# A bidirectional state-space layer with an expert attention layer: two table sets made one, norms moved to ScalarE, and one token tile in four read out by ScalarE and TensorE

## The chip, the cores and the metric

The kernel runs on one core of one Trainium2 chip. The engines are called by their short names: PE (TensorE), DVE (VectorE), ACT (ScalarE), POOL (GpSimd) and SP (SyncE, which only issues transfers). The metric is device time in microseconds (us) of one execution; lower is better.

## The reference

The input is `x` of 8 batches x 1024 tokens x 256 channels. Per batch: a layer norm with a modulation, a second layer norm, and a forward and a backward state-space scan over the tokens, each with 512 inner channels and 16 states. Then follow a gated sum, a third layer norm, and attention whose q, k, v and output projections are mixed from 16 experts by a routing weight per token.

```python
u = silu(causal_conv(u, 4 taps) + convb)          # per direction, 512 channels
dt = softplus(dtr @ Wdt + bdt);  A = -exp(Alog)
h = exp(dt * A) * h + (dt * u) * B_t               # state: 512 channels x 16
y_t = sum_n h[:, n] * C_t[n]  + u * D
y = y * silu(z);  out = y @ Wout
...
x = x + ga * (h + y_fwd + flip(y_bwd))
q, k, v = sum_e rw[:, e] * (h2 @ W[e])             # 16 experts
x = x + gb * (softmax(q k^T) v mixed by rw) @ Wo
```

## The kernel before

Every batch is cut into 4 units `s` (forward and backward, each in two halves of 512 tokens). A unit has 16 states `n` and four channel blocks `j` of 128, and so 64 slots; a batch has 256 slots and the kernel 2048. Channels lie on the partitions, tokens along the row.

In slot `r` the engines do the following core work, in this order on each engine:

- ACT writes the decay `dec = exp(dt * aneg)` of slot r+1, 128x512, into one of two PSUM banks (`dec`, DRING = 2). It first waits until the scan of slot r-1 has read that bank.
- POOL writes the scan's input `binp = dub * brow` of slot r+2 into a ring of four.
- DVE scans slot r (`TENSOR_TENSOR_SCAN`, L1576) into `hst`, and then reads out slot r-5 (`read_out`, L1556).
- PE turns slot r-4 (`turn`, L1038). In `turn` and `read_out` the four slots of a state no longer stand for channel blocks but for the four token tiles `t` of the half: four transposes bring `hst` of token tile t, all 512 channels, into a PSUM bank `hT` with tokens on the partitions. DVE's read-out multiplies it by `C` (`ct`, one number per token) and adds it to `acc`.

`turn` has a ring of three banks (HRING = 3): `turn(q)` waits for the last scan of its state and for `read_out(q-3)`. The other banks are two for `dec` and three (`side`) for everything else.

All other work is cut into pieces that are put behind the core work of a slot by a table written into the kernel (`TABLE`, one list per engine and 256 slots; `U:3.1` is piece 1 of stage U of unit 3; `-` and `+` mean the batch before and after). Each engine runs its list strictly in order. U and Z are input projections, Va and V the four convolution taps (matmuls by diagonal matrices), W the term `u * D` that starts `acc`, X, C, D the small projections for B, C and dt, yT and yo the output projection, `q` the expert projections, S to FO the attention. `normalise` (L1392) on DVE is the last step of each of the three layer norms per batch. ACT does softplus as Abs and Relu (stage D), then Exp over 128x2048 (`se`) and, in a later slot, Ln over 128x2048 (`sn`); `sl` and `zs` are Silu over 128x2048. Since Exp, Ln and Silu lie in different table sets as compiled, ACT loads a table before each of them and before the next decay.

The lines around the read-out are:

```python
first = carry[:, j, n:n + 1] if half else 0.0
dve.tensor_tensor_scan(hst[:, i % 2, j, :], dec[r % DRING][:], binp[:, r % RING, :], first,
                       ALU.mult, ALU.add).then_inc(s_scan, 1)
if not (seg == "first" and r < READ):
    read_out(b, r - READ)
```

Of the kernel before, what the change touches and what calls it, by code (L numbers as in the profile page):

```python
# [14 lines left out]
ALU = mybir.AluOpType  # L15
# [23 lines left out]
EPS = 1e-5  # L39
BIG = 1e30  # L40
RING = 4
DRING = 2
HRING = 3
# [6 lines left out]
READ = 5  # L50
BLEAD = 1
# [14 lines left out]
def banks_of(stage, k):  # L66
# [29 lines left out]
 0|  / W:0.1 / W:0.2 / W:0.3 yT:3.0-  # L96
 1| yT:3.1- / yo:3.0- / yT:3.2- yo:3.1- /
 2| yo:3.2- / yT:3.3- Va:1.0 / yo:3.3- / V:1.0
 3|  /  /  / Z:0.0 Z:0.1
 4|  / l_T.0- /  / Z:0.2 l_T.1-  # L100
 5| U:1.2 /  / Va:1.1 / l_T.2- l_T.3- V:1.1
 6|  / Va:1.2 /  / l_lg-
 7| U:1.3 V:1.2 q.0- /  / Va:1.3 V:1.3 /
 8| q.1- q.2- /  / W:1.0 / Xa:1
 9| X:1 / D:1.0 / U:2.0 D:1.1 / D:1.2
10| W:1.1 / q.3- / D:1.3 / q.4-
11|  / q.5- q.6- / Z:0.3 /
12|  / q.7- / U:2.1 q.8- C:1 /
13|  / q.9- W:1.2 / q.10- q.11- / q.12-
14| q.13- q.14- /  / q.15- /  # L110
15|  /  /  /
16| q.16- /  /  / q.17- W:1.3
17| q.18- /  / yT:0.0 q.19- / q.20- yo:0.0 Va:2.0
18| yT:0.1 / V:2.0 /  / q.21- U:2.2 q.22-
19|  / q.23- /  / q.24-
20| Va:2.2 / Va:2.1 /  / V:2.1
21| V:2.2 / q.25- /  / q.26- U:2.3
22| yT:0.2 /  / q.27- yo:0.1 Va:2.3 /
23| V:2.3 q.28- /  / q.29- q.30- /
24| q.31- q.32- /  / q.33- q.34- Xa:2 / X:2  # L120
25|  / D:2.0 /  / q.35- D:2.1 U:3.0
26| yo:0.2 /  / q.36- q.37- / D:2.2 q.38- D:2.3
27| yT:0.3 /  / q.39- q.40- / q.41- q.42-
28| q.43- / Z:1.0 / q.44- / yo:0.3
29|  / q.45- / Z:1.1 W:2.0 / Z:1.2
30| C:2 / W:2.1 / q.46- / q.47- Z:1.3
31| W:2.2 / q.48- /  / q.49- q.50-
32| q.51- /  / q.52- q.53- / W:2.3 q.54-
33| q.55- Va:3.0 / yT:1.0 / q.56- / V:3.0
34|  / yo:1.0 q.57- yT:1.1 /  /  # L130
35| yo:1.1 /  / yT:1.2 U:3.1 / q.58-
36| q.59- q.60- / U:3.2 /  / q.61- q.62- q.63-
37| a_T.0- a_T.1- / a_T.2- a_T.3- / S.0- / yT:1.3
38| Z:2.0 / PT.0- PV.0- / Z:2.1 OT.0- /
39| S.1- FOa.0- FO.0- / PT.1- / Va:3.1 / S.2- V:3.1 PV.1-
40| Va:3.2 / V:3.2 OT.1- / yo:1.2 / FOa.1-
41| FO.1- PT.2- U:3.3 / S.3- PV.2- / Va:3.3 OT.2- / V:3.3
42| FOa.2- / FO.2- / PT.3- W:3.0 / PV.3- S.4-
43|  / Xa:3 X:3 /  / D:3.0
44| OT.3- D:3.1 /  / D:3.2 / D:3.3 FOa.3-  # L140
45| FO.3- PT.4- /  / PV.4- S.5- / yo:1.3
46| OT.4- /  / FOa.4- FO.4- PT.5- /
47| W:3.1 PV.5- S.6- /  / W:3.2 / OT.5- Z:2.2 FOa.5-
48|  / FO.5- PT.6- /  / W:3.3 PV.6- C:3
49|  / OT.6- /  / S.7-
50|  / FOa.6- FO.6- PT.7- /  / PV.7- Z:2.3
51| OT.7- / yT:2.0 / FOa.7- FO.7- /
52|  / yT:2.1 / yT:2.2 / yo:2.0
53| yT:2.3 / yo:2.1 /  / yo:2.2
54|  / Z:3.0 /  / Z:3.1  # L150
55|  / Z:3.2 Z:3.3 p_T.0+ /  /
56| p_T.1+ / p_T.2+ p_T.3+ /  / U:0.0+ U:0.1+
57| Va:0.0+ Va:0.1+ /  / V:0.0+ / U:0.2+
58|  / V:0.1+ /  / Va:0.2+
59|  / U:0.3+ V:0.2+ /  / Va:0.3+ V:0.3+
60|  /  / U:1.0+ /
61| Xa:0+ X:0+ /  / D:0.0+ D:0.1+ / D:0.2+
62| D:0.3+ / W:0.0+ / yo:2.3 U:1.1+ /
63|  / C:0+ /  /
ACT  # L160
 0|  / W:0.1 /  / W:0.2
 1|  / W:0.3 /  /
 2|  /  /  /
 3|  / V:1.0 /  / Z:0.0
 4|  /  / l_T.0- Z:0.1 / l_T.1- Z:0.2
 5|  / U:1.2 /  / l_sq-
 6| V:1.1 / l_T.2- / l_T.3- /
 7| U:1.3 V:1.2 /  / l_ge- / V:1.3
 8| sl:1 /  /  / W:1.0
 9|  / X:1 / D:1.0 /  # L170
10| D:1.1 U:2.0 / W:1.1 / D:1.2 /
11| D:1.3 /  / se:1 / sn:1
12| Z:0.3 /  /  / C:1
13| U:2.1 /  / W:1.2 /
14|  /  /  /
15|  /  /  /
16|  /  /  / W:1.3
17| zs:0 /  /  /
18|  /  / V:2.0 /
# [106 lines left out]
60|  /  /  / dg:0.4+
61| p_base.2+ /  / p_base.3+ /
62|  /  /  /
63|  / ad:0.0+ ad:0.1+ dm:0.0+ dm:0.1+ ad:0.2+ /  / dm:0.2+ ad:0.3+
DVE  # L290
 0|  /  /  /
 1| yT:3.0- / yT:3.1- / yo:3.0- yT:3.2- /
 2| yo:3.1- / yT:3.3- yo:3.2- /  / yo:3.3-
 3| l_st- / l_n.0- /  /
 4| l_n.1- /  /  /
 5|  /  /  /
 6|  /  /  /
# [24 lines left out]
31| q.47- /  / q.48- /
32| q.49- q.50- / q.51- q.52- / q.53- / q.54-
33|  / q.55- /  / yT:1.0 q.56-
34|  / yo:1.0 / yT:1.1 /
35| q.57- yo:1.1 / yT:1.2 /  /
36| q.58- / q.59- / q.60- /
37| q.61- q.62- q.63- /  /  / S.0-
38| yT:1.3 / PV.0- /  /
39| S.1- / FO.0- /  / S.2- PV.1-  # L330
40|  /  / yo:1.2 /
41| FO.1- /  / PV.2- S.3- /
42|  /  / FO.2- /
43| PV.3- / S.4- /  /
44|  /  /  /
45|  / FO.3- / PV.4- / S.5-
46| yo:1.3 /  /  / FO.4-
47| PV.5- / S.6- /  /
48|  /  / FO.5- /
49| PV.6- /  /  /  # L340
50| S.7- /  / FO.6- / PV.7-
51|  /  /  /
52| FO.7- / yT:2.0 /  /
53| yo:2.0 yT:2.1 yT:2.2 / p_st+ yT:2.3 / p_n.0+ p_n.1+ / yo:2.1
54|  /  / yo:2.2 p_st2.0+ /
55| p_xn.0+ /  / p_st2.1+ / p_xn.1+
56|  /  /  /
57|  /  /  /
58|  /  /  /
59|  /  /  /  # L350
60|  /  /  /
61|  /  /  /
62|  /  /  /
63|  /  / yo:2.3 /
SP
 0| bl:3.1- /  /  /
 1| yo:3.0- / yo:3.1- / l_ld- /
 2|  /  / yo:3.2- / bl:3.2-
 3|  / yo:3.3- /  / bl:3.3-
 4|  /  /  /  # L360
 5| g_ld /  /  /
 6|  / w_ld.0- /  /
 7|  /  /  /
 8| bs:1 /  /  /
 9|  /  /  /
10|  /  / bl:0.0 /
11|  /  / w_ld.1- /
12|  /  / bl:0.1 /
13|  /  /  /
14|  /  /  / w_ld.2-  # L370
# [1256 lines left out]
```

## Time and profile before

| what | value |
|---|---|
| median of 3 runs | 5176.52 us (5173.44 to 5176.92) |
| the profiled execution | 5182.47 us |
| its span in the profile | 5180.5 us |
| instructions | 76515 |
| mean granted PE clock | 0.898 of full speed |
| core work in slots | from about 127 us to 4927 us, 2048 slots |

The first 127 us are the set-up and the first batch's norms. The last 254 us are the last batch's expert layer, with no scans beside it. Busy time is time in which an engine runs at least one instruction. PE's matmuls are pipelined, so its busy time also holds the filling of its pipe.

### The profile page before, as it was taken

To read this page: it belongs to the slowest core of one execution; us is meant where nothing else is said; L and a number is where in the kernel's file an instruction comes from. 1 tells how busy PE (TensorE), PEld (TensorE's weight loads), DVE (VectorE), ACT (ScalarE), POOL (GpSimd) and SP (SyncE) were. 2 spreads that over 40 slices of the span, in tenths; PEclk is the share of its full clock that TensorE was granted. 3 is DMA by queue.
4 is the path that set the end of the run, shared out by engine and by line. 5 is a ranking of instruction groups with operands and counts; after the bars stand their busy time and mean duration, and the time that the engine had idled before them with its cause. 6 is when DMAs were issued, how large, how long until landed. Compare 5 with 4: busy or idle time off the path is not lost. (4 is left out here: it accounts for less than half of the span.)

```text
span 5180.5 us, 76515 instructions
## 1 busy us (share of the span) xinstructions
PE 4204.0 (81%) x20784; PEld 3027.5 (58%) x20784; DVE 4668.2 (90%) x6640; ACT 2621.8 (51%) x4272; POOL 3526.4 (68%) x2929
## 2 busy tenths in 40 slices
PE   4777778897888878887888977888778878889786
PEld 1444456664566546665566645666456655666575
DVE  2998999999999999999999999999999999999951
ACT  2555455565554555454555555446555455555401
POOL 3776776678766876667766777667876678666611
PEclk7788789997999989998899988999889988999787
DMA  1111111111111111111111111111111111111110
GB/s 64 38 40 36 44 48 45 59 49 47 42 44 53 50 45 42 48 49 47 48 48 49 47 51 43 42 56 54 44 40 49 49 48 49 43 48 44 42 31 17
DMA packets 149247, 237.09 MB, mean 46 GB/s; under 512 B 19592, under 2 KB 70792, under 8 KB 147376
## 3 DMA queue, kind: packets, MB, share of 16 engines
q1 hardware_dynamic: 148784, 231.72, 14.3%
q8 instruction: 192, 3.15, 0.2%
q14 instruction: 271, 2.22, 0.1%
HBM read 205.40 MB, written 26.26 MB: 45 GB/s over the span
## 5 line engine op out<-in xcount | busy, mean ns | idle before, releaser
L1337 POOL TENSOR_TENSOR binp<-dub,brow 128x512 f32<-128x512 f32 x2048 | 2583.9, 1274 | 904.7 <-DVE hst L1576 790.3
L1193 ACT ACTIVATE dec<-dtb,aneg 128x512 f32<-128x512 f32 x2048 | 1406.3, 691 | 1607.4 <-DVE hst L1576 1590.8
L1038 PE MATMUL hT<-ident,hst 128*128 128x128 f32 x8192 | 1325.6, 298 | 597.6 <-DVE hst L1576 370.0
L1038 PEld LDWEIGHTS hT<-ident,hst 128*128 128x128 f32 x8192 | 1029.9, 152 | 1074.9 <-issue 559.2
L1556 DVE SCALAR_TENSOR_TENSOR acc<-hT,ct,acc 128x512 f32<-128x512 f32 x2048 | 1489.4, 727 | 20.4 <-PE hT L1038 19.9
L1576 DVE TENSOR_TENSOR_SCAN hst<-dec,carry,binp 128x512 f32<-128x512 f32 x1024 | 1306.3, 1276 | 82.0 <-ACT dec L1193 55.5
L1576 DVE TENSOR_TENSOR_SCAN hst<-dec,binp 128x512 f32<-128x512 f32 x1024 | 1244.3, 1215 | 127.7 <-POOL binp L1337 76.9
L976 PE MATMUL side<-wexp,h2T 128*128 128x192 f32 x3776 | 695.0, 332 | 39.7 <-DMA wexp<-in_wqkv 14.6
L976 PEld LDWEIGHTS side<-wexp,h2T 128*128 128x128 f32 x3776 | 619.0, 193 | 79.0 <-issue 45.4
L877 PE MATMUL side<-upad,cdiag 128*128 128x512 f32 x1024 | 484.0, 599 | 9.7 <-ACT us L1081 9.7
L1508 DVE SCALAR_TENSOR_TENSOR bufh<-side,rw,bufh 128x192 f32<-128x192 f32 x886 | 321.8, 411 | 11.7 <-PE side L976 11.7
L932 PE MATMUL side<-xnT,win 128*128 128x512 f32 x512 | 289.8, 702 | 1.9 <-ACT sz L1126 1.3
L1317 POOL TENSOR_TENSOR bufh<-attn,rw 128x1024 f32<-128x1024 f32 x64 | 121.7, 1902 | 238.3 <-DVE attn L1537 238.0
L877 PEld LDWEIGHTS side<-upad,cdiag 128*128 128x128 f32 x1024 | 181.7, 193 | 166.8 <-issue 161.7
L871 PE MATMUL side<-xnT,win 128*128 128x512 f32 x512 | 274.7, 667 | 2.1 <-ACT xnT L1066 1.3
L947 PE MATMUL side<-wout,yg 128*128 128x256 f32 x1000 | 257.9, 404 | 7.3 <-DVE bufh L1508 3.4
L1284 POOL TENSOR_TENSOR dtb<-dtb,dub 128x512 f32<-128x512 f32 x128 | 162.2, 1270 | 91.8 <-ACT dtb L1121 91.8
L947 PEld LDWEIGHTS side<-wout,yg 128*128 128x128 f32 x1000 | 194.8, 205 | 37.3 <-ACT us L1081 5.1
L895 PE MATMUL side<-ddiag,us 128*128 128x128 f32 x1024 | 164.5, 313 | 13.7 <-issue 5.7
L895 PEld LDWEIGHTS side<-ddiag,us 128*128 128x128 f32 x1024 | 151.7, 226 | 25.0 <-issue 10.5
L932 PEld LDWEIGHTS side<-xnT,win 128*128 128x128 f32 x512 | 108.1, 230 | 99.4 <-issue 94.2
L1289 POOL TENSOR_TENSOR dub<-dtb,us 128x512 f32<-128x512 f32 x128 | 162.2, 1272 | 0.1
(224 smaller groups left out, 4520.6 us busy)
## 6 DMA issues: line engine op xcount, KB each, us to landing
brow<-b_scratch SPq DMA_DIRECT2D x512, 256.0 KB, 3.2
wexp<-in_wqkv SPq DMA_DIRECT2D x64, 384.0 KB, 4.1
hyt<-partial_scratch SPq DMA_DIRECT2D x128, 128.0 KB, 2.9
bufx<-in_x SPq DMA_DIRECT2D x8, 1024.0 KB, 5.5
partial_scratch<-bufx SPq DMA_DIRECT2D x8, 1024.0 KB, 5.7
partial_scratch<-hyt SPq DMA_DIRECT2D x64, 128.0 KB, 1.7
wexp<-in_wo SPq DMA_DIRECT2D x8, 1024.0 KB, 6.9
out<-ft SPq DMA_DIRECT2D x64, 128.0 KB, 2.8
```

Of the source, the lines that this page charges most:

```text
L871: mm = pe.matmul(bk[0][:], win[back][:, k, j * P:(j + 1) * P], x[:, ::-1] if back else x, start=(k == 0), stop=(k == KD - 1))
L877: mm = pe.matmul(bk[0][:], cdiag[:, j, k, :], upad[:, j % 2, k:k + UL], start=(k == 0), stop=(k == NTAP - 1))
L895: mm = pe.matmul(bk[0][:, t * P:(t + 1) * P], us[:, j, t * P:(t + 1) * P], ddiag[:, j, :], start=True, stop=True)
L932: mm = pe.matmul(bk[0][:], win[back][:, k, DI + j * P:DI + (j + 1) * P], xnT[:, k, lo:lo + UL], start=(k == 0), stop=(k == KD - 1))
L947: mm = pe.matmul(bk[0][:, 0:D], yg[:, k % 2, j, :], wout[s // 2][:, j, :], start=(j == 0), stop=(j == J - 1))
L976: mm = pe.matmul(bk[0][:, h * QW:(h + 1) * QW], h2T[:, k, t * P:(t + 1) * P], wq[:, g % 2, k, e * QW:(e + 1) * QW], start=(k == 0), stop=( ...
L1038: mm = pe.transpose(hT[hbank(q)][:, j * P:(j + 1) * P], hst[:, i % 2, j, t * P:(t + 1) * P], ident[:])
L1193: act.activation(dec[r % DRING][:], dtb[:, s % 2, j, :], ACT.Exp, scale=aneg[s // 2][:, j, n:n + 1]).then_inc(s_dec, 1)
L1337: pool.tensor_tensor(binp[:, r % RING, :], dub[:, s % 2, j, :], brow[:, i % BROWS, :], ALU.mult)\
L1508: ins = dve.scalar_tensor_tensor(v, src, w, v, ALU.mult, ALU.add)
L1556: dve.scalar_tensor_tensor(acc[:, s % 2, t, :], hT[hbank(q)][:], ct[:, s % 2, t, n:n + 1], acc[:, s % 2, t, :], ALU.mult, ALU.add).then_in ...
L1576: dve.tensor_tensor_scan(hst[:, i % 2, j, :], dec[r % DRING][:], binp[:, r % RING, :], first, ALU.mult, ALU.add).then_inc(s_scan, 1)
```

## The change

- `HRING` goes from 3 to 2. The bank that is freed is `ysum`, which holds one sum open for a whole unit.
- Of the four token tiles, 0 to 2 (`FWD`) are read out as before. Tile 3 (`BACK`) is not read by DVE: ACT multiplies the bank by `ct` into SBUF (`weigh`, from `hT` to `wgt`, a ring of two), and PE transposes `wgt` back (`back`) with the result added to `ysum`. `back` of slot q stands two slots behind the read-out's place. `Y0` starts the sum with `u * D`, `YE` on ACT copies it to `ybuf` at the unit's end, and the stage yT takes tile 3 from there with no transpose. W is three tiles wide instead of four.
- `normalise` moves from DVE to ACT as an Identity with scale and bias (`p_n`, `p_xn`, `l_n`). POOL works out the bias with two small instructions more in `power`.
- Softplus is cut by channel block: Exp and Ln of 128x512 directly behind each other (`sp`), both from one table set, which the decay uses too. That set is loaded by name behind each Silu.
- The table of pieces is written anew for all engines.

```diff
-HRING = 3
+HRING = 2
+BACK = (3,)
+FWD = (0, 1, 2)
+GRING = 2
+BLAG = 2
...
+            def back(b, q):
+                i, n = q // J, BACK.index(q % J)
+                need(pe, s_wgt, done(b, len(BACK) * STEPS, len(BACK) * i + n))
+                for j in range(J):
+                    mm = pe.matmul(ysum[n][:, j * P:(j + 1) * P],
+                                   wgt[:, (len(BACK) * i + n) % GRING, j * P:(j + 1) * P], ident[:], is_transpose=True,
+                                   start=False, stop=(i % NS == NS - 1 and j == J - 1), skip_group_check=True)
+                mm.then_inc(s_back, 1)
...
                 need(pe, s_scan, done(b, SLOTS, J * i + J - 1))
-                need(pe, s_acc, reads_before(b, q))
+                need(pe, *read_of(b, held_by(q)))
...
-            def se(b, s, k, bk, tn, seg):
-                v = dtb[:, s % 2]
-                act.wait_ge(tk_["D"], done(b, 16, 4 * s + 3))
+            def sp_(b, s, j, *_):
+                v = dtb[:, s % 2, j, :]
+                act.wait_ge(tk_["D"], done(b, 16, 4 * s + j))
                 act.activation(v, v, ACT.Exp, scale=-1.0).then_inc(s_sp0, 1)
-
-            def sl_n(b, s, k, bk, tn, seg):
-                v = dtb[:, s % 2]
-                act.wait_ge(s_sp0, done(b, 4, s))
+                act.wait_ge(s_sp0, done(b, 16, 4 * s + j))
                 act.activation(v, v, ACT.Ln, bias=one[:, 0:1]).then_inc(s_sp1, 1)
...
+            def weigh(b, q):
+                i, n = q // J, BACK.index(q % J)
+                s, g = (i // NS if i >= 0 else NU - 1), len(BACK) * i + n
+                act.wait_ge(s_turn, done(b, SLOTS, q))
...
+                need(act, s_back, done(b, len(BACK) * STEPS, g - GRING))
+                act.activation(wgt[:, g % GRING, :], hT[hbank(q)][:], ACT.Copy,
+                               scale=ct[:, s % 2, q % J, i % NS:i % NS + 1]).then_inc(s_wgt, 1)
...
-                if not (seg == "first" and r < READ):
+                if (r - READ) % J in FWD and not (seg == "first" and r < READ):
                     read_out(b, r - READ)
...
 TABLE, PE, two of the 64 lines
-34|  / yo:1.0 q.57- yT:1.1 /  /
+34| Y0:2 Va:3.0 / U:3.1 V:3.0 yo:1.0 yT:1.1 /  / yT:1.2
-58|  / V:0.1+ /  / Va:0.2+
+58| U:0.2+ / V:0.1+ /  / Va:0.2+ V:0.2+
```

On DVE, in the middle of a unit, scans (`hst`) and read-outs (`acc`) alternate before the change:

```order
L1556 SCALAR_TENSOR_TENSOR acc<-hT1,ct,acc 128x512
L1576 SCALAR_TENSOR_TENSOR hst<-dec0,binp 128x512
L1556 SCALAR_TENSOR_TENSOR acc<-hT2,ct,acc 128x512
L1576 SCALAR_TENSOR_TENSOR hst<-dec1,binp 128x512
L1556 SCALAR_TENSOR_TENSOR acc<-hT0,ct,acc 128x512
L1576 SCALAR_TENSOR_TENSOR hst<-dec0,binp 128x512
L1556 SCALAR_TENSOR_TENSOR acc<-hT1,ct,acc 128x512
L1576 SCALAR_TENSOR_TENSOR hst<-dec1,binp 128x512
```

With the change the same place reads as follows; the digit of `hT` is the bank:

```order
L1640 SCALAR_TENSOR_TENSOR acc<-hT1,ct,acc 128x512
L1660 SCALAR_TENSOR_TENSOR hst<-dec1,binp 128x512
L1640 SCALAR_TENSOR_TENSOR acc<-hT0,ct,acc 128x512
L1660 SCALAR_TENSOR_TENSOR hst<-dec0,binp 128x512
L1660 SCALAR_TENSOR_TENSOR hst<-dec1,binp 128x512
L1640 SCALAR_TENSOR_TENSOR acc<-hT0,ct,acc 128x512
L1660 SCALAR_TENSOR_TENSOR hst<-dec0,binp 128x512
L1640 SCALAR_TENSOR_TENSOR acc<-hT1,ct,acc 128x512
```

One read-out in four is gone, so that two scans follow each other, and the banks alternate between two.

On PE, where the next batch's unit 0 begins (U with `win0`, then the taps with `cdiag`), the turns (`hst`) and pieces stand like this before the change:

```order
L1038 MATMUL hT2<-ident,hst 128x128 x4
L877 MATMUL side0<-upad,cdiag 128x512 x2
L877 MATMUL side1<-upad,cdiag 128x512 x2
L1038 MATMUL hT0<-ident,hst 128x128 x4
L1038 MATMUL hT1<-ident,hst 128x128 x4
L877 MATMUL side0<-upad,cdiag 128x512 x2
L1038 MATMUL hT2<-ident,hst 128x128 x4
L871 MATMUL side2<-xnT,win0 128x512 x2
L1038 MATMUL hT0<-ident,hst 128x128 x4
L1038 MATMUL hT1<-ident,hst 128x128 x4
L877 MATMUL side1<-upad,cdiag 128x512 x2
```

With the change, at the same stage:

```order
L888 MATMUL side2<-xnT,win0 128x512 x2
L1067 MATMUL hT1<-ident,hst 128x128 x4
L888 MATMUL side0<-xnT,win0 128x512 x2
L1067 MATMUL hT0<-ident,hst 128x128 x4
L1067 MATMUL hT1<-ident,hst 128x128 x4
L894 MATMUL side1<-upad,cdiag 128x512 x2
L1067 MATMUL hT0<-ident,hst 128x128 x4
L1075 MATMUL ysum0<-ident,wgt 128x128 x4
L894 MATMUL side1<-upad,cdiag 128x512 x2
L894 MATMUL side2<-upad,cdiag 128x512 x2
L1067 MATMUL hT1<-ident,hst 128x128 x4
L1067 MATMUL hT0<-ident,hst 128x128 x4
```

Behind every fourth turn stands a `back` (`ysum0<-ident,wgt`), and between two turns there may be four taps in a row behind it (the two rows of `cdiag` x2 behind `ysum0`, ahead of `hT1`). The listing counts each matmul that the program issues; the trace has two for each of them on fp32 data, and one for a transpose.

On ACT, the softplus of a backward unit (`dtb<-dtb`) before the change has table loads on both sides of Ln:

```order
L1193 ACTIVATE dec1<-dtb,aneg1 128x512
L1116 ACTIVATE dtb<-dtb 128x2048
L1179 ACTIVATE carry<-hst 128x4
L1193 ACTIVATE dec0<-dtb,aneg1 128x512
L1193 ACTIVATE dec1<-dtb,aneg1 128x512
L1193 ACTIVATE dec0<-dtb,aneg1 128x512
L1121 ACT_TABLE_LOAD
L1121 ACTIVATE dtb<-dtb,one 128x2048
L1193 ACT_TABLE_LOAD
L1193 ACTIVATE dec1<-dtb,aneg1 128x512
```

With the change it stands in pairs without a table load:

```order
L1289 ACTIVATE dec0<-dtb,aneg1 128x512
L1289 ACTIVATE dec1<-dtb,aneg1 128x512
L1269 ACTIVATE wgt<-hT1,ct 128x512
L1185 ACTIVATE dtb<-side0,vecs1 128x512
L1186 ACTIVATE dub<-side0,vecs1 128x512
L1252 ACTIVATE carry<-hst 128x4
L1289 ACTIVATE dec0<-dtb,aneg1 128x512
L1191 ACTIVATE dtb<-dtb 128x512
L1193 ACTIVATE dtb<-dtb,one 128x512
L1191 ACTIVATE dtb<-dtb 128x512
L1193 ACTIVATE dtb<-dtb,one 128x512
L1289 ACTIVATE dec1<-dtb,aneg1 128x512
```

The two instructions per channel block and the `wgt` row are new; the two loads are gone.

## Rows read from the trace of the kernel before

**Rows 1.** the page's part 1: busy time, share of the span, instructions

```profile
PE 4204.0 (81%) x20784; PEld 3027.5 (58%) x20784; DVE 4668.2 (90%) x6640; ACT 2621.8 (51%) x4272; POOL 3526.4 (68%) x2929
```

**Rows 2.** windows: engines' busy time (x), then PEclk, DMA share, GB/s

```profile
127.00:4927.00 4800.00, 3955.88 (x19686) 2832.30 (x19687) 4550.97 (x6328) 2559.56 (x4147) 3443.90 (x2846) 0.91 0.15 46
4927.00:5181.00 254.00, 192.91 (x960) 169.62 (x958) 90.58 (x249) 28.52 (x69) 37.80 (x32) 0.83 0.08 24
```

**Rows 3.** waits of DVE: us in total, times, longest us

```profile
DVE hst L1576 <- ACT dec L1193: 91.0, 82, 3.4
DVE hst L1576 <- POOL binp L1337: 79.9, 22, 58.0
...
DVE hst L1576 <- PE hT L1038: 26.2, 33, 3.0
...
DVE acc L1556 <- PE hT L1038: 19.9, 23, 1.9
```

**Rows 4.** instruction groups of DVE: xcount | busy us, mean ns | idle before

```profile
L1556 DVE SCALAR_TENSOR_TENSOR acc<-hT,ct,acc 128x512 f32<-128x512 f32 x2048 | 1489.4, 727 | 20.4 <-PE hT L1038 19.9
...
L1392 DVE TENSOR_SCALAR h2T<-bufh,mvh,rsx 128x256 f32<-128x256 f32 x64 | 75.4, 1238 | 3.5 <-POOL rsx L1235 3.5
L1392 DVE TENSOR_SCALAR bufh<-x2f,mvl,rsx 128x256 f32<-128x256 f32 x64 | 57.7, 962 | 5.8 <-POOL rsx L1235 5.8
...
L1392 DVE TENSOR_SCALAR bufh<-bufx,mvx,rsx 128x256 f32<-128x256 f32 x64 | 50.2, 854 | 2.2 <-POOL rsx L1235 2.2
```

**Rows 5.** timeline of DVE from 3660 us: start us, us, instruction

```profile
3662.88 1.27 DVE L1576 TENSOR_TENSOR_SCAN hst<-dec,carry,binp 128x512 f32<-128x512 f32 x1
3664.07 0.72 DVE L1556 SCALAR_TENSOR_TENSOR acc<-hT,ct,acc 128x512 f32<-128x512 f32 x1
3664.71 1.27 DVE L1576 TENSOR_TENSOR_SCAN hst<-dec,carry,binp 128x512 f32<-128x512 f32 x1
...
3675.52 0.75 DVE L1556 SCALAR_TENSOR_TENSOR acc<-hT,ct,acc 128x512 f32<-128x512 f32 x1 [1.93 <-PE hT L1038]
```

**Rows 6.** instruction groups of ACT: xcount | busy us, mean ns | idle before

```profile
L1193 ACT ACTIVATE dec<-dtb,aneg 128x512 f32<-128x512 f32 x2048 | 1406.3, 691 | 1607.4 <-DVE hst L1576 1590.8 <-issue 8.2
L1193 ACT ACT_TABLE_LOAD x95 | 121.9, 1283 | 1.7
...
L1076 ACT ACTIVATE upad<-side 128x512 f32<-128x512 f32 x128 | 74.9, 585 | 0.0
...
L1121 ACT ACTIVATE dtb<-dtb,one 128x2048 f32<-128x2048 f32 x32 | 64.1, 2004 | 0.4
```

**Rows 7.** timeline of ACT around a table load: start us, us, instruction

```profile
3280.52 0.69 ACT L1193 ACTIVATE dec<-dtb,aneg 128x512 f32<-128x512 f32 x1 [0.17 <-DVE hst L1576]
3281.23 1.28 ACT L1130 ACT_TABLE_LOAD   x1
3282.52 1.91 ACT L1130 ACTIVATE sz<-sz 128x2048 f32<-128x2048 f32 x1
```

**Rows 8.** timeline of PE in the same stretch: start us, us, instruction

```profile
3665.75 5.42 PE L871 MATMUL side<-xnT,win 128*128 128x512 f32 x8
...
3671.45 3.60 PE L877 MATMUL side<-upad,cdiag 128*128 128x512 f32 x8
3674.89 1.04 PE L1038 MATMUL hT<-ident,hst 128*128 128x128 f32 x8
...
3677.48 0.60 PE L1038 MATMUL hT<-ident,hst 128*128 128x128 f32 x4
```

**Rows 9.** PE matmuls of W: xcount | busy us, mean ns | idle

```profile
L895 PE MATMUL side<-ddiag,us 128*128 128x128 f32 x1024 | 164.5, 313 | 13.7 <-issue 5.7 <-DVE ft L1546 4.9 <-DVE bufh L1508 2.8
```

**Rows 10.** windows of 20 and 100 us, columns as in Rows 2

```profile
3480.00:3500.00 20.00, 20.00 (x100) 13.89 (x99) 16.96 (x27) 10.05 (x22) 13.94 (x12) 1.00 0.04 14
3480.00:3580.00 100.00, 93.94 (x515) 68.09 (x513) 91.19 (x131) 64.39 (x113) 80.48 (x67) 1.00 0.12 38
3640.00:3660.00 20.00, 10.65 (x40) 7.01 (x40) 19.79 (x32) 6.68 (x12) 14.84 (x15) 0.81 0.05 14
```

More of the change, by code:

```diff
@@ L337 @@
-46| yo:1.3 /  /  / FO.4-
+45|  / FO.3- / PV.4- / S.5- yo:1.3
+46|  /  / FO.4- /
 47| PV.5- / S.6- /  /
-48|  /  / FO.5- /
+48|  / FO.5- /  /
 49| PV.6- /  /  /
[L341 to L346, printed above, removed]
+50| S.7- /  / FO.6- /
+51| PV.7- /  /  /
+52| FO.7- / yT:2.0 /  / yT:2.1
+53| yo:2.0 / yT:2.2 p_st+ /  / yT:2.3
+54| yo:2.1 /  / yo:2.2 / p_st2.0+
@@ L617, in program @@
         side = [ctx.enter_context(nc.psum_tensor(f"side{i}", [P, 512], F32)) for i in range(SIDE)]
-        modb = (hT + dec)[1:4]
+        ysum = [ctx.enter_context(nc.psum_tensor(f"ysum{i}", [P, 512], F32)) for i in range(len(BACK))]
+        modb = (hT + dec + side)[1:4]
         sems = {}
@@ L1061, in _, with normalise, p_n, p_xn @@
             ins.then_inc(s_ac, 1)
+            def normalise(dst, src, w, i, s_end):
+                for t in range(4 * i, 4 * i + 4):
+                    ins = act.activation(dst[:, t, :], src[:, t, :], ACT.Identity, bias=nmx[:, w, t:t + 1],
+                                         scale=rsx[:, w, t:t + 1])
+                ins.then_inc(s_end, 1)
+            def p_n(b, s, i, *_):
+                act.wait_ge(s_pw, done(b, 1, 0))
+                need(act, s_pb, done(b - 1, 4, 3))
+                normalise(bufh, bufx, 0, i, s_pn)
+            def p_xn(b, s, i, *_):
+                act.wait_ge(s_pw2, done(b, 2, i))
+                normalise(xnt, bufh, 1, i, s_pxn)
+            def l_n(b, s, i, bk, tn, seg):
+                act.wait_ge(s_pw3, done(b, 1, 0))
+                act.wait_ge(s_pb, 4 * B if seg == "epilogue" else done(b + 1, 4, 3))
+                normalise(bufh, x2f, 2, i, s_ln)
             def p_T(b, s, i, bk, tn, seg):
@@ L1194, in core @@
                                scale=aneg[s // 2][:, j, n:n + 1]).then_inc(s_dec, 1)
-            walk("ACT", act, {"p_T": p_T, "U": U, "V": V, "sl": sl, "W": W, "X": X, "C": C, "D": Dt, "se": se, "sn": sl_n, "Z": Z,
+            walk("ACT", act, {"YE": YE, "p_n": p_n, "p_xn": p_xn, "l_n": l_n,
+                       "p_T": p_T, "U": U, "V": V, "sl": sl, "W": W, "X": X, "C": C, "D": Dt, "sp": sp_, "Z": Z,
                        "zs": zs, "l_T": l_T, "l_sq": l_sq, "l_ge": l_ge, "a_T": a_T, "E": E, "PT": PT, "OT": OT},
-                 core, lambda: None)
+                 core, lambda: [weigh(B - 1, q) for q in range(SLOTS - READ, SLOTS) if q % J in BACK])
         @block.gpsimd
```

637 lines of the change are left out of this document (338 added, 299 removed).

## The prediction

> **What bounds the kernel now.** I read the busy times first, then the same in windows, the groups of instructions on DVE, its waits, and a short timeline. DVE is busy for 90% of the span, PE for 81%, POOL 68%, ACT 51% [rows 1]. The 2048 slots lie between 127 and 4927 us, and there DVE is busy 4551 of 4800 us, so only 249 us are idle [rows 2]. So DVE sets the pace of the slots. The reader should see in its waits that what does stop it is small and spread: 91.0 us for ACT's decay, 79.9 for POOL (58 of it once, at the start: the largest single wait of that row), 26.2 and 19.9 for PE's transposes [rows 3]. PE comes second at 3956 of 4800 us, and that is near enough to matter once DVE gets lighter. The tail of 254 us has no scans, and DVE is busy only 91 us in it [rows 2].
>
> **The change part by part.**
>
> *Read-outs removed.* 512 of the 2048 read-outs leave DVE, 727 ns each [rows 4]. What one costs on the path is less, since DVE's instructions overlap: from scan start to scan start it takes 3664.71 - 3662.88 = 1.83 us, and from scan start to read-out start 1.19 us [rows 5]. A read-out thus costs 0.64 us, and 512 of them 328 us.
>
> *Norms removed.* The three rows of the normalise line are 75.4 + 57.7 + 50.2 = 183.3 us for 192 instructions [rows 4]; less 0.08 us of overlap each it is 168. Seven eighths of them stand beside scans: 147 us. The rest stands in the set-up and in the tail, where the next step waits for the norm whichever engine does it: I take nothing for it.
>
> *ACT's new work.* weigh is a copy of 128x512 out of PSUM with a scale. It is not in the trace; the nearest rows are the copy to upad at 585 ns and the decay, with a scale per partition, at 691 [rows 6]. I take 0.65, so 512 of them are 333 us; the bounds are 300 and 354. The norms are at most 192 x 0.585 = 112 us. Softplus as eight instructions of 512 (0.69 each, as the decay) instead of two of 2048 (2.0 [rows 6]) adds 1.5 us in each of 32 units, about 50. The table loads fall from six to four per unit, 64 x 1.283 [rows 6] = 82 us less. ACT goes from 2622 to about 3035 us and stays well under DVE. The trace prices a switch by the load alone: the decay at 3280.52 ends at 3281.21, the load begins at 3281.23, and the Silu follows it directly at 3282.52 [rows 7]. The Trainium skill, page "ScalarE: Activation LUTs", section "What ACT_TABLE_LOAD costs", counts 1.38 us of draining on top, about 2.66 us per switch; no row here shows that drain. By it each block around Ln would lose 5.3 us instead of 2.6, I would take 0 instead of +20 for the lateness below, and the sum would be 4814.
>
> What counts on ACT is lateness. A decay may start when the scan two slots before it has ended. In one slot in four there is now no read-out between, so DVE arrives 0.64 us sooner, and weigh stands ahead of the following decay. Behind weigh are queued that decay (DVE waits for it) and all pieces, among them what frees PE's side banks. p_n and l_n now stand on ACT's queue and wait there for DVE's statistics and POOL's power, with the decay queued behind. Against this, the long block of Ln between two loads is gone from 32 units. The 82 waits for decays sum to 91 us [rows 3]; between nothing and a doubling I take +20.
>
> *PE's new work.* back adds 2048 transposes. A turn of four alone takes 0.60 us and two in a row 1.04, so the second costs 0.44 [rows 8]. back mostly stands behind a turn: 512 x 0.44 = 225 us, and by the lone price 307. W loses a quarter of its 1024 matmuls (164.5 us [rows 9]), yT a quarter of its transposes, and Y0 gives back as much as W saved: about -20 in all. PE in the slots goes from 3956 to 4161, while DVE goes to 4551 - 475 = 4076. They are about even. If DVE kept its 249 idle us, the slots would take 4325 and PE would be 96% busy in them.
>
> Where PE is already full, DVE's relief gives nothing. In 3480 to 3500 us PE is busy 20.00 of 20 us and DVE 16.96; in the 100 us from 3480, 93.9 and 91.2, at a full clock [rows 10]. That is the attention of each batch. A batch of 256 slots takes 4800 / 8 = 600 us, so 100 us hold 43 slots. In them 11 backs cost 4.7 us, while DVE's 11 read-outs would have given 6.9. That gain goes, and about half of the cost is paid on top: 9 us per batch.
>
> *Two banks instead of three.* turn(q) now waits for the read-out of q-2, which DVE ends one slot later than that of q-3. For the pieces ahead of turn(q), PE has the time from the release of the turn before to DVE's read-out of q, less two turns (1.3 us). Before, that is four scans and three read-outs, 4 x 1.19 + 3 x 0.64 - 1.3 = 5.4 us. For tile 0 it becomes three scans and one read-out, 2.9 us, for tile 2 it becomes 3.6. Two tap pieces (eight matmuls in the trace) take 3.60 us [rows 8], so a piece of taps, U, Z or yo costs about 1.8. Even with three banks a read-out waited 1.93 us [rows 5], shortly behind U's block of 5.42 at a lower clock and that of 3.60 [rows 8]. The new table has some twenty slots per batch with two such pieces (3.5 us) or more behind one turn. At a quarter of a us each that is 5 us per batch.
>
> Together PE costs 14 us in each of 8 batches, 112 us. The bounds are 0 (all of it lies beside DVE) and 225 (every back is on the path at 0.44).
>
> *Sum*, against the profiled execution's 5182.5: -328 - 147 + 20 + 112 = 4839.5. That execution lies 6 us above the median of the runs, so I predict 4834 us, 6.6% less. 0.2% (10 us) is about what a measurement of this kernel can tell from no change.
>
> **The rivals.**
>
> *A. Forecast, chance 0.50:* DVE's relief is taken mostly, PE gives part back. 4770 to 4900.
>
> *B. PE hides it all, 0.22.* A denser PE is granted a higher clock: in 3640 to 3660 PE is busy half the time at 0.81, in 3480 to 3580 94% at 1.00 [rows 10]. PE's idle time falls, so the low stretches may go. Then the 112 falls away: 5182.5 - 475 + 0 to 20 - 6 = 4700 to 4725, with some spill up to 4765.
>
> *C. PE is the bound, 0.24.* All backs on the path: 5182.5 - 475 + 225 + 20 - 6 = 4946, and 5028 at the lone price. For it speaks that the two engines' loads are even; against it that DVE waits only 46 us for turns now [rows 3].
>
> *D. Slower, 0.03.* The two-bank ring alone: if each turn comes late, DVE waits in each of 2048 slots. The gain of 475 is eaten from 475 / 2048 = 0.23 us per slot on. At 0.3 us it gives 5182.5 - 475 + 614 - 6 = 5316. Against it: a turn of 0.60 us has two scans and a read-out in which to run, and most slots hold under 2 us of pieces.
>
> The last 0.01 is no change.
>
> The range goes from 4700, all of B, to 4960, where C at the marginal price ends. It leaves out about 2 in 10. Faster 0.96, same 0.01, slower 0.03.
>
> **What would show it.** In the profile after, DVE should be busy about 4180 us, with 1536 read-outs at 727 ns and a pitch of 1.19 us where two scans meet. PE should be at 90% or more of its span with a mean clock above 0.898. DVE's wait for turns should rise from 46 to 100 to 200 us, mostly in the attention and where taps are dense; that for decays to about 110. weigh should take 0.6 to 0.7 us, 128 table loads should remain plus a few. The prediction is wrong if DVE's idle time in the slots stays near 249 us (then B) or passes 500 (then C), or if read-outs wait for turns in plain slots with no pieces (then D).

## The result

| | before | after |
|---|---|---|
| median us | 5176.72 (5173.44 to 5187.36, 4 runs) | 5034.35 (5028.65 to 5036.65, 4 runs) |
| the profiled execution, its span | 5182.47, 5180.5 | 5036.65, 5034.8 |
| mean granted PE clock | 0.898 | 0.934 |

The ratio is 0.972, with a 95% interval of 0.9703 to 0.9737. The kernel is 142 us (2.8%) faster, where 343 were forecast, and the time lies 74 us above the range.

The page's busy times after the change, which answer to [rows 1]:

```profile
PE 4318.6 (86%) x22704; PEld 3189.6 (63%) x22704; DVE 4193.2 (83%) x5936; ACT 2957.1 (59%) x5136; POOL 3532.7 (70%) x2993
```

DVE's busy time is down by 4668.2 - 4193.2 = 475.0 us. That this is the prediction's 328 + 147 to the microsecond is chance: 147 was only the norms' part beside scans, and experiments 2, 8 and 6 below take the 475 apart into 168 for all norms and 317 for the read-outs, less 10 of new work. And DVE's idle time over the whole span rose from 5180.5 - 4668.2 = 512 to 5034.8 - 4193.2 = 842 us: 329 more, and 475 - 329 = 146 is the gain. PE did not fill that gap either: it is idle for 716 us, at a higher clock.

The slots now lie between 123 and 4778 us. The windows that answer to [rows 2]:

```profile
127.00:4780.00 4653.00, 4069.17 (x21607) 2994.68 (x21608) 4093.16 (x5647) 2880.99 (x4977) 3444.14 (x2898) 0.94 0.16 48
4780.00:5034.00 254.00, 193.83 (x967) 170.03 (x965) 84.10 (x239) 33.73 (x79) 38.49 (x34) 0.82 0.07 22
```

The tail is as long as before. In the slots DVE is idle 4653 - 4093 = 560 us instead of 249, so 311 of the 329 us are there. DVE's waits in the slots alone (us in total, times, longest us) show in what:

```profile
DVE hst L1660 <- ACT dec L1289: 131.4, 121, 4.6
DVE acc L1640 <- PE hT L1067: 92.9, 112, 4.5
DVE hst L1660 <- POOL binp L1438: 75.1, 82, 3.0
DVE ytmp L1516 <- PE side L976: 47.6, 33, 3.6
DVE hst L1660 <- PE hT L1067: 43.3, 62, 2.3
DVE ft L1629 <- PE side L1058: 37.6, 49, 1.3
DVE bufx L1603 <- PE side L1023: 19.7, 23, 2.3
DVE attn L1620 <- issue: 14.2, 8, 1.9
DVE bufh L1591 <- PE side L1005: 12.5, 22, 0.9
```

Against [rows 3] every row has grown: decays by 40 us, turns (`acc` and `hst` from `hT`) from 46 to 136, POOL's product from 22 us (79.9 less the 58.0 at the start) to 75. Below them are rows that hardly existed before: in the slots of before, `ytmp` waited 6.7 us for PE and `ft` 4.7. No single wait is the answer; there are simply many more short ones.

The work itself went as forecast. One read-out in four is gone, and each `wgt` takes 672 ns (groups: xcount | busy us, mean ns | idle before):

```profile
L1640 DVE SCALAR_TENSOR_TENSOR acc<-hT,ct,acc 128x512 f32<-128x512 f32 x1536 | 1117.6, 728 | 95.1 <-PE hT L1067 94.6
...
L1269 ACT ACTIVATE wgt<-hT,ct 128x512 f32<-128x512 f32 x512 | 344.3, 672 | 35.2 <-PE hT L1067 35.2
...
L1075 PE MATMUL ysum<-ident,wgt 128*128 128x128 f32 x2048 | 331.7, 288 | 0.3 <-ACT wgt L1269 0.3
...
L1117 ACT ACTIVATE bufh<-bufx,nmx,rsx 128x256 f32<-128x256 f32 x64 | 33.0, 588 | 71.6 <-POOL nmx L1335 71.6
```

One place that returns in four of the eight batches shows how a short stall is made. First DVE from 1810 us (start us, us, instruction, in brackets the idle time before it and its releaser):

```profile
1815.61 1.28 DVE L1660 TENSOR_TENSOR_SCAN hst<-dec,carry,binp 128x512 f32<-128x512 f32 x1 [0.36 <-ACT dec L1289]
1820.08 0.75 DVE L1640 SCALAR_TENSOR_TENSOR acc<-hT,ct,acc 128x512 f32<-128x512 f32 x1 [3.18 <-PE hT L1067]
```

PE in the same stretch:

```profile
1812.92 0.66 PE L1067 MATMUL hT<-ident,hst 128*128 128x128 f32 x4
1813.50 1.88 PE L941 MATMUL side<-xd,wdt 16*128 16x512 f32 x2
1815.32 3.78 PE L888 MATMUL side<-xnT,win 128*128 128x512 f32 x4
1818.89 1.06 PE L1067 MATMUL hT<-ident,hst 128*128 128x128 f32 x4
```

And the engines' windows around it, columns as in [rows 2]:

```profile
1810.00:1814.00 4.00, 4.00 (x16) 1.79 (x15) 3.82 (x5) 3.85 (x8) 3.21 (x4) 0.97 0.18 57
1815.00:1819.00 4.00, 4.00 (x6) 1.52 (x6) 1.53 (x2) 3.97 (x7) 2.27 (x2) 0.50 0.89 304
```

The read-out at 1820.08 needs the turn that starts at 1818.89. Ahead of that turn PE has U's four matmuls, and they take 3.78 us because the granted clock there is 0.50, the lower of the two levels (1.2 GHz); from 1810 to 1814, just before, PE had been busy all the time at 0.97. At 1800.83, at the full clock of 2.4 GHz, the same four take 1.88. DVE's read-out stands one slot behind its turn and finds nothing to cover that, so DVE waits 3.18 us. The four waits at this place (3.08 to 4.54 us) make 14 of the 92.9 us. All the others are shorter.

### The profile page after: what moved, and what is told of

Read it like the earlier page. It is cut to its first block and busy times, and to the rows that moved or that the text cites. A ratio compares the mean times of both kernels' runs of the same rounds, so it can differ in the third digit from the quotient of the medians.

```text
span 5034.8 us, 80752 instructions
## 1 busy us (share of the span) xinstructions
PE 4318.6 (86%) x22704; PEld 3189.6 (63%) x22704; DVE 4193.2 (83%) x5936; ACT 2957.1 (59%) x5136; POOL 3532.7 (70%) x2993
## 5 line engine op out<-in xcount | busy, mean ns | idle before, releaser
L1067 PEld LDWEIGHTS hT<-ident,hst 128*128 128x128 f32 x8192 | 999.0, 148 | 850.7 <-DVE acc L1640 322.9
L1660 DVE TENSOR_TENSOR_SCAN hst<-dec,carry,binp 128x512 f32<-128x512 f32 x1024 | 1293.3, 1273 | 123.0 <-ACT dec L1289 68.3
L1660 DVE TENSOR_TENSOR_SCAN hst<-dec,binp 128x512 f32<-128x512 f32 x1024 | 1227.0, 1212 | 199.4 <-POOL binp L1438 112.4
L1640 DVE SCALAR_TENSOR_TENSOR acc<-hT,ct,acc 128x512 f32<-128x512 f32 x1536 | 1117.6, 728 | 95.1 <-PE hT L1067 94.6
L1269 ACT ACTIVATE wgt<-hT,ct 128x512 f32<-128x512 f32 x512 | 344.3, 672 | 35.2 <-PE hT L1067 35.2
L1075 PE MATMUL ysum<-ident,wgt 128*128 128x128 f32 x2048 | 331.7, 288 | 0.3 <-ACT wgt L1269 0.3
L888 PE MATMUL side<-xnT,win 128*128 128x512 f32 x512 | 269.0, 652 | 4.6 <-DVE bufh L1591 3.3
L1075 PEld LDWEIGHTS ysum<-ident,wgt 128*128 128x128 f32 x2048 | 261.5, 150 | 0.5 <-ACT wgt L1269 0.5
L949 PE MATMUL side<-xnT,win 128*128 128x512 f32 x512 | 249.0, 610 | 9.7 <-DVE yg L1509 9.7
L1153 ACT ACTIVATE us<-side,vecs 128x512 f32<-128x512 f32 x128 | 87.2, 682 | 160.0 <-PE side L894 159.5
```

What stands on the lines that cost most here:

```text
L888: mm = pe.matmul(bk[0][:], win[back][:, k, j * P:(j + 1) * P], x[:, ::-1] if back else x, start=(k == 0), stop=(k == KD - 1))
L1067: mm = pe.transpose(hT[hbank(q)][:, j * P:(j + 1) * P], hst[:, i % 2, j, t * P:(t + 1) * P], ident[:])
L1075: mm = pe.matmul(ysum[n][:, j * P:(j + 1) * P], wgt[:, (len(BACK) * i + n) % GRING, j * P:(j + 1) * P], ident[:], is_transpose=True, start ...
L1269: act.activation(wgt[:, g % GRING, :], hT[hbank(q)][:], ACT.Copy, scale=ct[:, s % 2, q % J, i % NS:i % NS + 1]).then_inc(s_wgt, 1)
L1640: dve.scalar_tensor_tensor(v, hT[hbank(q)][:], ct[:, s % 2, t, n:n + 1], v, ALU.mult, ALU.add)\
```

## The experiments

Each was timed beside the kernel before, whose median lay between 5173 and 5180 us from group to group; a time is followed by the ratio to before and its 95% interval. A step of 11 to 16 us between two experiments is therefore known only roughly.

**1. The ring alone.** Is a bank less worth 40 us or hundreds? The kernel before, with two banks:

```diff
-HRING = 3
+HRING = 2
```

> The kernel before with one edit: two banks for the turned state instead of three; the third is left unused. Theory R (the ring of two banks is what ate DVE's relief): DVE waits for turns in its read-outs and scans rise from 46 us to 150 or more, and the time is 5270 or more. Theory P (the 2048 added transposes make PE late): the ring by itself costs at most 40 us, 5177 to 5217. Theory S (PE has as much work as DVE, and any tightening of either shows): 5200 to 5260.

5544.26 us, 1.0722 [1.0704, 1.0741]: 371 us slower. The waits of PE show the mechanism:

```profile
PE hT L1038 <- DVE acc L1556: 949.4, 723, 5.0
```

It was 222.1 us before. In the old order of pieces the two-bank ring costs nine times what I had allowed, and rival D's size is real. DVE idles 331 us more, but only 91 of them are waits for turns (46 before, 137 here, where theory R said 150 or more). 76 are waits of `bufh` for `q`'s matmuls, 66 for decays and 54 of `ytmp` for the output projection: work of PE and ACT that comes late as well.

**2. Norms on ACT and the named table set alone**, all else as before (the edit is the diff's `normalise` on ACT, POOL's bias, and a `preload_act_table_set` behind each Silu):

> The kernel before with only two parts of the change: the three norms on ACT (each piece at the slot where it stood on DVE, with POOL's two small instructions) and the table set of Exp and Ln loaded by name behind each Silu. All four tiles are still read out by DVE, three banks, the old order of the other pieces. If the norms are worth what the prediction took (147 us), it takes 5030, and then the whole of the measured gain (142 us) would be theirs and the read-out part would have given nothing. If p_n and l_n hold up the decays behind them on ACT, it takes 5080 to 5150.

5080.56 us, 0.9818 [0.9798, 0.9839]: 93 faster.

**3 and 4. The two parts of it apart.** Norms only:

> The kernel before with only the norms moved to ACT; table loads as before. Together with the run that has both (5081) it splits the 93 us gained there. By the prediction's sum the norms are worth most of it, 5080 to 5110. If the shorter block around Ln is what helped, it takes 5120 or more.

5094.7 us, 0.9852 [0.983, 0.9874]: 82 faster, where DVE's busy time falls by 168 (4668.2 to 4500.3). Table set only:

> The kernel before with the named table set alone, 64 loads fewer; 5160 to 5176 by the difference of the two runs with and without it (14 us). By a price of 1.28 us per load all 64 on the path would give 82 us, 5095.

5159.27 us, 0.9972 [0.9962, 0.9983]: 16 faster. With the norms on ACT, waits arise which were not there. ACT's waits of experiment 2:

```profile
ACT dec L1218 <- DVE hst L1583: 1489.3, 1265, 8.1
ACT bufh L1068 <- POOL nmx L1263: 138.4, 16, 27.6
```

The norm stands on ACT until POOL has its bias, and the decay behind it stands with it. DVE's waits for decays go from 91.0 to 112.4, for `binp` from 79.9 to 107.0, for `stx` from 1 to 15.

**5 and 6. The change without the sum on PE**, with two banks and with three. The edit takes `back`, `Y0` and `YE` away (ACT still weighs, but no longer waits for the sum):

```diff
-                q = r - READ - BLAG
-                if q % J in BACK and not (seg == "first" and q < 0):
-                    back(b, q)
...
-                y = (ybuf[:, BACK.index(k), :] if k in BACK else bk[0][:]).rearrange("p (j t) -> p j t", j=J)
+                y = sz[:, :, at:at + P] if k in BACK else bk[0][:].rearrange("p (j t) -> p j t", j=J)
```

> The changed kernel without the sum of tile 3 on PE: ACT still weighs the tile, but the transposes back, the start of the sum and its copy are left out, and tile 3's output is taken from other data. Two banks. Theory P: PE loses 330 busy us and the time falls by 150 or more, to 4880 or less. Theory R: it stays within 60 us of the changed kernel, 4975 to 5034. Theory S: 4900 to 4960.

> As the one before (no sum of tile 3), and with the freed bank given to the ring of the turned state: three banks. Against the two-bank one it prices the ring where DVE is light. Theory R: at least 100 us less than with two banks, about 4800. Theory P: within 40 us of it. Theory S: 40 to 100 us less.

With two banks 5044.93 us, 0.9749 [0.9733, 0.9765]; with three 4988.41 us, 0.9635 [0.9614, 0.9656]. The 2304 matmuls of the sum are gone (22704 to 20400), and the kernel isn't faster, but 11 us slower. The third bank is worth 56 us. Rival C falls here.

**7. As many transposes, but with nobody waiting for them.** To experiment 5 are added four transposes of constant data where `back` stood, into the free bank:

```diff
+                q = r - READ - BLAG
+                if q % J in BACK and not (seg == "first" and q < 0):
+                    for j in range(J):
+                        pe.transpose(spare[:, j * P:(j + 1) * P], wx[0][:].rearrange("p j x -> p (j x)")[:, 0:P], ident[:])
```

> As the changed kernel without the sum of tile 3 (two banks, 5045), and where the transposes back stood PE makes as many transposes of constant data into the bank that is free, which wait for nothing. Theory G (the added transposes cost nothing because PE has idle time at those places, and what it idles costs it its clock): the mean clock goes from 0.908 back to about 0.93, and the time is 5025 to 5050. Theory H (the clock has no part in it, and the wait of the sum for ACT's weighing is hidden): the time is 5045 within 10 us or more, and the mean duration of taps and projections does not change against the run without the sum.

5028.82 us, 0.9712 [0.9687, 0.9737]: 16 us faster than experiment 5, with more work. PE's busy time and clock in experiments 5, 7 and after are 4187.0 at 0.908, 4301.2 at 0.932 and 4318.6 at 0.934. The page's lines of experiment 5 and of 7:

```profile
PE 4187.0 (83%) x20400; PEld 2985.2 (59%) x20400; DVE 4183.2 (83%) x5936; ACT 2940.3 (58%) x5104; POOL 3532.2 (70%) x2993
```

```profile
PE 4301.2 (85%) x22440; PEld 3155.9 (63%) x22440; DVE 4195.7 (83%) x5936; ACT 2940.6 (58%) x5104; POOL 3533.6 (70%) x2993
```

With the clock the matmuls get shorter: those of U and Z take 655 ns in experiment 5 and 634 in 7, those of the turns 297 and 290. The sum thus costs nothing by its load, since the clock gives back what it takes. How much more than that it gives is less sure, as the intervals of experiments 5 and 7 just touch.

**8. The new order of pieces with all four tiles on DVE**, three banks, and the change's norms and softplus (`BACK = ()`, `FWD = (0, 1, 2, 3)`, `HRING = 3`):

> The changed kernel with its new order of pieces and its norms and softplus, but all four tiles read out by DVE as before, three banks, no weighing and no sum (tile 3's output transpose is left out and its output is taken from other data). Against the kernel before with norms and table set alone (5081) it prices the new order; against the run with three banks and no sum (4988) it prices taking 512 read-outs off DVE, 328 us by the prediction. If PE and the chains between engines are what bounds, the difference to 4988 is under 150 us, so 5050 to 5130. If DVE still sets the pace, it is 5250 or more.

5186.3 us, 1.002 [1.0007, 1.0032]. That is 106 us slower than experiment 2, which has the same work in the old order but for softplus, which is in pairs only here (and but for 128 matmuls of tile 3's output transpose, left out here). DVE waits 94 us for turns (49 in experiment 2), although the ring has three banks in both. The difference to experiment 6 is 198 us and lies between the two forecasts, under 150 and over 260.

**9 and 10. The change in the old order of pieces**, as it is (two banks), and without the sum (three banks). Of the table, PE's row 34 as an instance:

```diff
-34| Y0:2 Va:3.0 / U:3.1 V:3.0 yo:1.0 yT:1.1 /  / yT:1.2
+34| Y0:2 V:3.0 / yo:1.0 q.57- yT:1.1 /  /
```

> The whole change in code (two banks, sum on PE, norms on ACT, softplus in pairs) with the order of pieces of the kernel before, with only those pieces moved that must move. It prices the new order with two banks. The kernel before with two banks took 5544, 370 us more than with three. Theory R2 (the old order leans on the third bank, and the new order was what paid for taking it away): 5200 to 5400. If the order matters little: 5034 to 5100.

> The code of the change without the sum of tile 3 (output of tile 3 taken from other data), three banks, and the old order of pieces. The new order costs about 100 us where there are three banks (5186 with four read-outs on DVE, against 5081 in the old order), and 512 read-outs off DVE gave 198. If both hold here it takes 4880 to 4920. If the old order cannot follow a lighter DVE, it takes 4990 or more, as the new order does.

5248.3 us, 1.0142 [1.0124, 1.016], and 4940.18 us, 0.9555 [0.9539, 0.9571]. So with two banks the new order is worth 214 us, and without it the change would have been slower than before. With three banks and no sum the old order is 48 us better; 4940 lies between the two forecasts too. Both kernels have softplus in pairs, so this 48 is the order alone; if it is the same with all tiles on DVE, the other 58 of experiment 8's 106 are softplus's.

**11 and 12. Do the pieces behind a turn hold the next one up?** In the kernel before, PE's pieces of a slot are put ahead of its turn, with three banks and with two:

```diff
-                    core(b, r, seg)
-                    pieces(row, b, seg)
+                    if engine == "PE":
+                        pieces(row, b, seg)
+                        core(b, r, seg)
```

> The kernel before with three banks and the pieces ahead of the turn, the control of the run with two banks. With three banks PE waits for read-outs only 222 us in all, so by theory Q little is to be had: 5130 to 5200. If the turns' lateness counts, 5200 or more.

> The kernel before with two banks (5544), and PE issues the pieces of a slot ahead of the slot's turn instead of behind it (one piece of yT stands a slot later). Theory Q (with two banks PE's list stands still at the turn, 949 us in all, and the pieces queued behind it come late for DVE and ACT): the pieces no longer stand behind the turn that waits, and a good part of the 370 us comes back, 5250 to 5420. If what costs is that the turns themselves come late for the read-out, it gets worse, above 5560, since each turn now stands behind its slot's pieces.

5555.27 us, 1.0749 [1.0731, 1.0767], and 5613.07 us, 1.0852 [1.0831, 1.0873]. My idea that the order within a slot would mend the two-bank ring fell; 5613 is what the expectation gave if the turns themselves come late. And with three banks it costs as much as a bank: a turn that starts later by one slot's pieces is as bad as a ring shorter by one. DVE now waits for the turns themselves (experiment 11):

```profile
DVE hst L1580 <- PE hT L1042: 243.9, 164, 5.0
DVE acc L1560 <- PE hT L1042: 211.2, 186, 5.6
```

**13 to 15. A lighter PE.** Half of the matmuls of U, Z and `q` are left out: before, after, and in experiment 6.

```diff
-                for k in range(KD):
+                for k in range(1):
```

> The kernel before with half the matmuls of the expert projections and of the input projections U and Z left out (one of two contraction blocks), some 500 us of PE's busy time; outputs differ accordingly. All else is as before. If DVE sets the pace before the change, it stays at 5130 to 5175.

> The changed kernel with the same half of those matmuls left out. Theory L (PE's load is what keeps DVE's relief from showing): 4850 or less, near the 4707 to 4730 of the unhindered sum. Theory K (it is the ring of two banks and the chains of small steps between the engines, whatever PE's load): 4950 to 5034.

> Three banks, no sum of tile 3 and the same half of the matmuls left out: PE light and its ring long. Theory L: 4730 to 4800. Theory K with the ring as its largest part: 4850 to 4900. If it stays above 4900, what holds DVE is neither PE's load nor the ring but ACT and POOL.

5151.48 us, 0.9932 [0.9911, 0.9953]; 4952.87 us, 0.9563 [0.954, 0.9587]; 4949.96 us, 0.9549 [0.9528, 0.957]. A lighter PE gives 28 us before, 82 after, 38 with three banks and no sum. It is nearer to the path than before, but not the bound. A part of the relief is lost, as the granted clock falls with the load (to 0.856, 0.912 and 0.870): PE's busy time is down by 355, 409 and 343 us, where some 500 were said. Experiment 14 came out at theory K's lower end. Experiment 15 is above both theories, and its expectation put such a rest on ACT and POOL; the rows name PE as well. With a light PE *and* three banks *and* no sum, DVE's waits are still these:

```profile
DVE hst L1620 <- ACT dec L1252: 125.2, 135, 3.6
DVE hst L1620 <- POOL binp L1400: 121.1, 76, 57.9
DVE acc L1600 <- PE hT L1054: 80.1, 89, 2.8
DVE ft L1589 <- PE side L1045: 80.0, 54, 8.8
```

**16. The change with the norms back on DVE:**

> The changed kernel with the norms back on DVE (168 us of its work) at the slots where they stood on ACT. In the old order moving them to ACT gave 82 us. If DVE no longer sets the pace, they cost little there: 5034 to 5070. If it still does in most slots: 5110 or more.

5087.98 us, 0.982 [0.9798, 0.9841]. That is between the two forecasts. The norms on ACT are worth 54 us here, for 154 us of DVE's work (4347.6 to 4193.2). Of the kernels that compute the whole reference, none that I ran is below the changed one.

The medians form a chain from before to after:

| step | us | change | predicted |
|---|---|---|---|
| before | 5177 | | |
| norms on ACT (3) | 5095 | -82 | -147 |
| named table set (2) | 5081 | -14 | 0 |
| new order, softplus in pairs, three banks (8) | 5186 | +106 | 0 |
| tile 3 off DVE (6) | 4988 | -198 | -328 |
| third bank taken (5) | 5045 | +56 | +40 |
| sum on PE (after) | 5034 | -11 | +72 |
| ACT's lateness | in the rows above | | +20 |

## Why the prediction was wrong

**Right.** Of the engines DVE is the one whose relief pays most, and its busy time came out at 4193 us, against about 4180 (that the 475 fits to the microsecond is chance, as said above). A `wgt` takes 0.67 us (0.6 to 0.7 said), DVE's waits for turns are 138 us (100 to 200 said), and 128 table loads remain. Its waits for decays are 131 us, where about 110 were said. The clock rose above 0.898, to 0.934. Faster, at 0.96, came true.

**The step that failed** is the one between the busy times and the sum: that each microsecond taken off DVE beside scans is a microsecond off the path, while DVE's 249 idle us in the slots stay as they are and only PE and a little of ACT take something back (+112 and +20). Measured, the read-outs gave 198 of 328 and the norms 82 of 147, and that with three banks and without a single transpose of the sum. Some 40% of each relief turns into DVE's idle time at once. From experiment 8 to 6, where the read-outs go, DVE idles 117 us more: its waits for turns rise by 58, those of `ft` for PE by 21, those for decays by 17 and for POOL's product by 15. And taken back last instead of first, the norms are worth no more than 54 (experiment 16). In [rows 2] DVE was busy for 95% of the slots; I read that as a bound with some slack. It hid the waits of four engines' lists on each other, each a little later than the scan had need of it. Once DVE is quicker, they show.

What stands ahead of a late decay shows a part of how. For each wait of DVE for `dec` in the slots I took the unbroken run of ACT's work (no idle time over 0.06 us) that ends with that decay, and counted the wait once. Before, Exp or Ln of softplus stands in the run for 34 of the 91 us; after, for 11 of 131, so here the change did what the prediction had said. The long Silu of `us` with its two loads went from 18 to 27 us. All ten of its runs now begin with an `us` copy that had waited for PE's taps, against one of fifteen before. Norms stand in 24 us, the other long Silu in 17 (6 before), and 52 us (33 before) have only short pieces ahead. One of the ten, whose ACT rows stand under "The table loads":

```profile
1805.19 2.46 DVE L1660 TENSOR_TENSOR_SCAN hst<-dec,carry,binp 128x512 f32<-128x512 f32 x2 [2.84 <-ACT dec L1289]
```

A piece that waits for PE holds up a decay on ACT, and this the scan on DVE. DVE's waits for POOL's product rose by 53 us in the slots. Without the one long wait at the start they are 22 us before, 46 with norms and table set alone (experiment 2), 44 in the new order (8), 60 with the read-outs gone (6) and 75 after. So nearly half came with the norms on ACT, for which POOL works out the bias. POOL's own waits for the DMA of `brow` rose too, from 108.6 to 184.1 us. But that came with the new order (103.4 in experiment 2, 175.7 in 8), where DVE's waits for the product did not rise.

**PE (+112)** had both parts wrong, in opposite directions. The transposes, 72 us of it (9 per batch), cost nothing: with and without them the time differs by 11 to 16 us, the other way (experiments 5 and 7). PE was 86% busy, not 90 or more: in the slots its busy time rose by 113 us (3956 to 4069) at the higher clock, where 205 had been added up. So rival C, "all on the path, 4946 to 5028", is refuted although its upper time nearly came out; DVE's idle time in the slots also passed 500 us, which I had named as its sign. That sign was a bad one: it shows that DVE waits, but not for what. The ring, 40 us of it (5 per batch), costs 56 in the new order and 371 in the old one. My estimate by the slots' two-bank windows came near only since the order had been rewritten; what I left out is the price of that rewriting, 48 us where the ring is long (experiment 10 against 6), or up to 106 with softplus in it (experiment 8). I have not run softplus in pairs alone, so its share stays open.

**Rival D** had the right size. In the kernel before, a bank less costs 0.18 us per slot (371 / 2048), near the 0.23 that would have eaten the gain. Its mechanism, DVE waiting for late turns, is only a part: 91 of the 331 us that DVE idles more in experiment 1. With the old order the changed kernel is slower than before (5248). The 0.03 was thus low: I had looked only at where the new order has two pieces behind a turn, not at what it had to give up to have so few.

**The table loads.** The named set gave 16 us alone and 14 beside the norms, where 82 us of load time left ACT. A load still costs its own time and nothing more. ACT after the change:

```profile
1798.66 0.69 ACT L1153 ACTIVATE us<-side,vecs 128x512 f32<-128x512 f32 x1 [1.31 <-PE side L894]
1799.24 0.68 ACT L1289 ACTIVATE dec<-dtb,aneg 128x512 f32<-128x512 f32 x1
1799.95 1.28 ACT L1158 ACT_TABLE_LOAD   x1
1801.24 1.91 ACT L1158 ACTIVATE us<-us 128x2048 f32<-128x2048 f32 x1
1803.17 1.28 ACT L1159 ACT_TABLE_LOAD   x1
1804.47 1.30 ACT L1289 ACTIVATE dec<-dtb,aneg 128x512 f32<-128x512 f32 x2
```

From the decay's end (1799.92) to the load are 0.03 us, and from the Silu's end (1803.15) 0.02. The Trainium skill, page "ScalarE: Activation LUTs", section "What ACT_TABLE_LOAD costs", adds 1.38 us of draining to each switch; the trace disagrees, as it did before the change, so the alternative sum of 4814 had no ground.

**What stays open.** With a part of PE's load, the sum and the short ring taken away at once the kernel stands at 4950, and DVE's waits are spread over the same rows as after. Which of the chains between the engines would have to be loosened first isn't shown. From experiment 8 to 6 the read-outs leave DVE and 512 weighings of 0.67 us come to ACT in one step, so what the weighing itself costs isn't known; DVE's waits for decays rise by 17 us there. In the old order, the step from experiment 2 to 10 takes off the same read-outs and gives 141 us with softplus in pairs included; the two can't be told apart there. A longer ring for `brow` and a turn issued one slot later in the changed kernel were not tried.

## What to carry to other kernels

When an engine is busy 95% of its time beside others that each run a strict list, don't book its relief at full: in this kernel 35 to 60% came through, and the rest showed up as many short waits for all the others. A PSUM bank in the ring between PE and DVE is a resource of its own (56 to 371 us here), and so is the order that makes a shorter ring bearable (at least 48 us): price both apart, by building the shorter ring into the old kernel first. Work added to an engine with gaps can be free; leave it out once, and put it back with nobody waiting for it, before blaming it.

## What the runs showed of the hardware

- Transposes into PE's gaps raise the clock. The 2040 of experiment 7 took the mean granted clock from 0.908 to 0.932 and the time down by 16 us (ranges 5041 to 5052 and 5019 to 5039). Leaving out matmuls lowers it: 0.898 to 0.856 in experiment 13. The Trainium skill, page "TensorE: Matmul & The Clock Gate", section "Part 4: PE-mode transpose", says that the full clock does not engage for transposes, which don't count as busy in the same way. For transposes placed among ordinary matmuls the measurement says otherwise, and it decides here.
- The same multiplication on DVE takes longer when its first input is in SBUF: `yg` from `side` (PSUM) 680 ns (664 to 692), from `ybuf` (SBUF) 991 (676 to 1739). The Trainium skill, page "SBUF — State Buffer", section "Who interferes with whom", has DVE contend with POOL when both of its inputs are in SBUF; the two rows agree. It makes 32 x 0.31 = 10 us of the change's price:

```profile
L1509 DVE TENSOR_TENSOR yg<-side,sz 128x512 f32<-128x512 f32 x95 | 64.5, 680 | 8.9 <-PE side L968 8.4 <-ACT sz L1202 0.4
L1509 DVE TENSOR_TENSOR yg<-ybuf,sz 128x512 f32<-128x512 f32 x32 | 31.7, 991 | 12.2 <-PE side L976 12.2
```

- A norm of 128x256 takes ACT 588 to 590 ns, while DVE took 854 to 1238 for it [rows 4].
